# First attention layer: memory matrices without zero blocks, read and updated by small row- and column-tiled matmuls

### Which function is being tuned?

```python
x = x + _L0_attn_a_ref(_layernorm(x, axis=-1), ...)      # x: 16 x 512 x 128, float32
...
HEADS, DIM_HEAD, SEG = 16, 64, 32
def step(carry, inp):                                    # one segment, for all sequences and heads
    mem, z = carry
    q_s, k_s, v_s, qn_s, kn_s = inp                      # q_s and k_s with rope, qn_s and kn_s without
    scores = jnp.einsum('bhnd,bhmd->bhnm', q_s, k_s) * SCALE
    scores = jnp.where(mask, scores, -jnp.inf)
    sdpa = jnp.einsum('bhnm,bhmd->bhnd', jax.nn.softmax(scores, axis=-1), v_s)
    sq = elu1(qn_s)
    num = jnp.einsum('bhnk,bhkv->bhnv', sq, mem)
    den = jnp.einsum('bhnk,bhk->bhn', sq, z)[..., None]
    out = beta * (num / (den + 1e-06)) + (1.0 - beta) * sdpa
    sk = elu1(kn_s)
    prev_v = jnp.einsum('bhnk,bhkv->bhnv', sk, mem) / jnp.einsum('bhnk,bhk->bhn', sk, z)[..., None]
    mem = mem + jnp.einsum('bhnk,bhnv->bhkv', sk, v_s - prev_v)
    z = z + sk.sum(axis=2)
    return ((mem, z), out)
...
out = o @ w_out
```

### What was edited?

The memory is kept as 64 x 65 blocks per head and sequence with no zeros: heads 0 to 7 lie in rows 0 to 63, heads 8 to 15 in rows 64 to 127, and the columns of the weights of q and k, and the rows of the output weights, are loaded in that pairing. A read is now one matmul per head and sequence (64 rows, 32 columns of TensorE), an update one per head and sequence (32 rows, 64 columns). `ubd` and the three copies that filled it are gone, GpSimd writes `u` itself; the memory additions are two per tile on 128 rows instead of eight on 64. The output multiplication on VectorE is cut in two. The order changes too: the projection of k comes behind `attend` on TensorE and its relus behind the copy of `attend`'s result on ScalarE; `output` and `add_x` come ahead of the updates.

```diff
@@ tiles
-        mem = sb("a_mem", [P, NG, HP, BG, 2 * MC])
-        ubd = sb("a_ubd", [P, BG, HA, MC])
+        mem = sb("a_mem", [P, NG, 2, BG, HP // 2, MC])
+        u = sb("a_u", [P, HA, MC])
...
-        UPDATE_BANKS = (6, 4, 4, 6)
+        UPDATE_BANK = 4
@@ sync
-            for dst, src in ((idf, ident), (maskf, seg_mask), (wq, w_qkv)):
+            for dst, src in ((idf, ident), (maskf, seg_mask), (wq[:, 2 * INNER:], w_qkv[:, 2 * INNER:])):
                 sp.dma_start(dst[:], src).then_inc(s_const, 16)
+            for i in range(2):
+                for a in range(2):
+                    c = i * INNER + a * HP * DA
+                    sp.dma_start(wq[:, i * INNER:(i + 1) * INNER].rearrange("p (h a d) -> p a h d", a=2, d=DA)[:, a],
+                                 w_qkv[:, c:c + HP * DA].rearrange("p (h d) -> p h d", d=DA)).then_inc(s_const, 16)
...
@@ vector
-            def spread_u(t):
-                dve.wait_ge(s_u, t + 1)
-                for b in (0, 1):
-                    rows = slice(SEG * b, SEG * (b + 1))
-                    last = nc.vector.tensor_copy(ubd[rows, b, :, 0:DA], heads(pv_[rows, :]))
-                last.then_inc(s_ubd01, 1)
-
...
                 dve.wait_ge(s_dq, t * 3 + 3)
-                read_by(4, dq[:, 2, :], on[:]).then_inc(s_on, 1)
+                for a in range(2):
+                    last = nc.vector.tensor_tensor(on[:].rearrange("p (q j a d) -> p a q j d", q=2, a=2, d=DA)[:, a], mem_read(4)[:, 2 * a:2 * a + 2, :, 0:DA],
+                                                   dq[:, 2, a * HP:(a + 1) * HP].rearrange("p (q j) -> p q j", q=2).unsqueeze(3).broadcast_to([P, 2, HP // 2, DA]), ALU.mult)
+                last.then_inc(s_on, 1)
 
             def add_mem(t, g, half_):
-                for k in (2 * half_, 2 * half_ + 1):
-                    dve.wait_ge(s_dm, t * 4 + (k + 1))
-                    for a in range(2):
-                        rows = slice(DA * a, DA * (a + 1))
-                        m = mem[rows, g, 2 * k:2 * k + 2, :, a * MC:(a + 1) * MC]
-                        b0 = UPDATE_BANKS[k]
-                        last = nc.vector.tensor_tensor(m, ps[rows, b0:b0 + 2, 0:BG * MC].rearrange("p h (b m) -> p h b m", m=MC), m,
-                                                       ALU.add)
-                    last.then_inc(s_mem, 1)
+                m = mem[:, g, half_].rearrange("p b j m -> p b (j m)")
+                dve.wait_ge(s_dm, t * 2 + (half_ + 1))
+                nc.vector.tensor_tensor(m, ps[:, UPDATE_BANK:UPDATE_BANK + BG, 0:HP // 2 * MC], m, ALU.add).then_inc(s_mem, 1)
...
                 transpose_p(t)
-                spread_u(t)
                 rope_products(0, sn, tn)
                 rope_products(1, sn, tn)
+                add_x(t, g, s)
                 add_mem(t, g, 0)
-                add_x(t, g, s)
                 add_mem(t, g, 1)
@@ gpsimd
-                nc.gpsimd.tensor_tensor(pv_[:], v[:, g % 2, :], pv_[:], ALU.subtract).then_inc(s_u, 1)
-                pool.wait_ge(s_u, t + 1)
-                pool.nop(nofuse=True)
-                rows = slice(3 * SEG, P)
-                nc.gpsimd.tensor_copy(ubd[rows, 3, :, 0:DA], heads(pv_[rows, :])).then_inc(s_ubd3, 1)
-                pool.wait_ge(s_ubd3, t + 1)
+                nc.gpsimd.tensor_tensor(u[:, :, 0:DA], heads(v[:, g % 2, :]), heads(pv_[:]), ALU.subtract).then_inc(s_u, 1)
@@ scalar
-            def spread_u(t):
-                act.wait_ge(s_u, t + 1)
-                rows = slice(2 * SEG, 3 * SEG)
-                nc.scalar.activation(ubd[rows, 2, :, 0:DA], heads(pv_[rows, :]), ACT.Copy).then_inc(s_ubd2, 1)
...
             def both(t, g, s, tn, gn, sn, ahead):
                 keep_v(tn, gn % 2)
                 relus(0, tn, gn % 2)
+                keep_oT(t)
                 relus(1, tn, gn % 2)
-                spread_u(t)
-                keep_oT(t)
                 negative_exp(0, tn)
                 negative_exp(1, tn)
                 keep_ropes(tn)
@@ tensor
             def read_memory(i, t, g, b0, sem_):
                 for hp in range(HP):
+                    q, j = hp // 4, hp % 4
                     for b in range(BG):
-                        rows = slice(SEG * b, SEG * (b + 1))
-                        last = nc.tensor.matmul(ps[rows, b0 + hp // 2, (hp % 2) * 2 * MC:(hp % 2 + 1) * 2 * MC],
-                                                sT[:, i, hp, rows], mem[:, g, hp, b, :],
-                                                start=(hp % 2 == 0), stop=True, skip_group_check=True)
+                        toks = slice(SEG * b, SEG * (b + 1))
+                        for a in range(2):
+                            dims = slice(DA * a, DA * (a + 1))
+                            last = nc.tensor.matmul(ps[toks, b0 + 2 * a + q, j * MC:(j + 1) * MC],
+                                                    sT[dims, i, hp, toks], mem[dims, g, q, b, j, :], start=True, stop=True)
                 last.then_inc(sem_, 1)
...
-            def update(t, g, half_, tv=None):
+            def update(t, g, half_):
                 if half_ == 0:
-                    pe.wait_ge(s_ubd01, t + 1)
-                    pe.wait_ge(s_ubd2, t + 1)
-                    pe.wait_ge(s_ubd3, t + 1)
-                    if tv is not None:
-                        pe.wait_ge(s_vc, tv + 1)
-                for k in (2 * half_, 2 * half_ + 1):
-                    if k == 1:
-                        output(t)
-                    if half_:
-                        pe.wait_ge(s_mem, t * 4 + 2)
-                        pe.wait_ge(s_x1, t + 2)
-                    for hp in (2 * k, 2 * k + 1):
-                        for a in range(2):
-                            h = 2 * hp + a
-                            last = nc.tensor.matmul(ps[DA * a:DA * (a + 1), UPDATE_BANKS[k] + hp % 2, 0:BG * MC], sk[:, g % 2, h * DA:(h + 1) * DA],
-                                                    ubd[:, :, h, :], start=True, stop=True)
-                    last.then_inc(s_dm, 1)
+                    pe.wait_ge(s_u, t + 1)
+                    pe.wait_ge(s_x1, t + 2)
+                else:
+                    pe.wait_ge(s_mem, t * 2 + 1)
+                for j in range(HP // 2):
+                    for a in range(2):
+                        hp = half_ * (HP // 2) + j
+                        for b in range(BG):
+                            toks = slice(SEG * b, SEG * (b + 1))
+                            last = nc.tensor.matmul(ps[DA * a:DA * (a + 1), UPDATE_BANK + b, j * MC:(j + 1) * MC],
+                                                    sk[toks, g % 2, (2 * hp + a) * DA:(2 * hp + a + 1) * DA], u[toks, a * HP + hp, :], start=True, stop=True)
+                last.then_inc(s_dm, 1)
...
                 project_v(tn)
                 pe.wait_ge(s_tk, t + 1)
-                project_qk(tn)
+                project_q(tn)
                 attend(t, g)
-                update(t, g, 0, tn)
+                project_k(tn)
+                output(t)
                 transpose_rope(0, tn)
+                pe.wait_ge(s_vc, tn + 1)
+                update(t, g, 0)
                 transpose_rope(1, tn)
                 update(t, g, 1)
```

More of the change, by code:

```diff
@@ L113, in attn_a_layer @@
         s_S, s_mx, s_sub, s_pe, s_sum, s_prs, s_pn, s_pT = (sem(f"a_{n}_s") for n in ("S", "mx", "sub", "pe", "sum", "prs", "pn", "pT"))
-        s_prev, s_rdk, s_tk, s_u, s_ubd01, s_ubd2, s_ubd3 = (sem(f"a_{n}_s") for n in ("prev", "rdk", "tk", "u", "ubd01", "ubd2", "ubd3"))
+        s_prev, s_rdk, s_tk, s_u = (sem(f"a_{n}_s") for n in ("prev", "rdk", "tk", "u"))
         s_num, s_dq, s_on = (sem(f"a_{n}_s") for n in ("num", "dq", "on"))
@@ L132, in read_by @@
         def read_by(b0, scale, out):
-            return nc.vector.tensor_tensor(out.rearrange("p (b c m) -> p b c m", b=4, c=4), mem_read(b0)[:, :, :, 0:DA],
+            return nc.vector.tensor_tensor(out, mem_read(b0)[:, :, :, 0:DA],
                                            scale.rearrange("p (b c) -> p b c", b=4).unsqueeze(3).broadcast_to([P, 4, 4, DA]), ALU.mult)
-        UPDATE_BANKS = (6, 4, 4, 6)
+        UPDATE_BANK = 4
         def by_head(ap, n):
@@ L144, in clear_memory @@
             ns.memset(mem[:, gs], 0.0).then_inc(s_clear[half_], 1)
-            for a in range(2):
-                eng.wait_ge(s_clear[half_], a + 1)
-                ns.memset(mem[DA * a:DA * (a + 1), gs, :, :, (a + 1) * MC - 1:(a + 1) * MC].rearrange("p g h b m -> p (g h b) m"),
-                          1e-6).then_inc(s_clear[half_], 1)
+            eng.wait_ge(s_clear[half_], 1)
+            ns.memset(mem[:, gs, :, :, :, DA:MC].rearrange("p g q b j m -> p (g q b j) m"), 1e-6).then_inc(s_clear[half_], 1)
         block = ctx.enter_context(nc.Block())
@@ L184, in _ @@
                 sp.dma_start(dst[:], src).then_inc(s_late, 16)
-            sp.dma_start(wo[:], w_out.rearrange("(h p) d -> p h d", p=P)).then_inc(s_late, 16)
+            for a in range(2):
```

(37 more changed lines are left out.)

### What does the profiler show before the change?

The page is one execution under the profiler, slowest core; times in us unless marked ns, Lnnn a source line. Parts: engine busy times, 40 slices in busy tenths (PEclk is TensorE's granted clock), DMA queues, the critical chain, the costliest instruction groups (busy, mean ns, idle before and its releaser), DMA issues. The chain is left out here.

```text
span 3001.2 us, 73907 instructions
## 1 busy us (share of the span) xinstructions
PE 2662.8 (89%) x29889; PEld 1741.8 (58%) x29889; DVE 2272.2 (76%) x3983; ACT 1675.6 (56%) x2307; POOL 1130.2 (38%) x794
## 2 busy tenths in 40 slices
PE   5999999999999999999999579999999999999977
PEld 3666666666666666666666345555555555555543
DVE  5888888888888888888888467666677766666653
ACT  3555555555555555555555145555555555555554
POOL 5555555555555555555555111111111111111110
PEclk9999999999999999999999789999999999999988
DMA  1000000000000000000000300000000000000000
GB/s 51 7 7 5 7 7 7 7 7 7 7 7 7 7 7 7 7 5 7 7 7 5 90 9 20 18 18 18 18 15 18 18 18 18 18 18 18 19 5 8
DMA packets 54196, 41.99 MB, mean 14 GB/s; under 512 B 2987, under 2 KB 47574, under 8 KB 53846
## 3 DMA queue, kind: packets, MB, share of 16 engines
q1 hardware_dynamic: 53974, 38.48, 4.4%
HBM read 29.29 MB, written 8.39 MB: 13 GB/s over the span
## 5 line engine op out<-in xcount | busy, mean ns | idle before, releaser
L312 DVE TENSOR_TENSOR a_mem<-a_ps,a_mem 64x520 f32<-64x520 f32 x512 | 356.0, 695 | 124.6 <-PE a_ps L584 119.3
L1092 DVE TENSOR_REDUCE b_nm<-b_ps 128x2 f32<-128x1024 f32 (+6 forms) x432 | 394.6, 944 | 52.7 <-PE b_ps L1399 48.0
L379 POOL TENSOR_TENSOR a_rc<-a_rc,a_rn 128x1024 f32<-128x1024 f32 x128 | 301.1, 2373 | 247.5 <-DVE a_rn L254 247.4
L1265 ACT ACTIVATE b_PT<-b_ps 128x512 f32<-128x512 f32 (+1 forms) x768 | 351.7, 530 | 69.8 <-PE b_ps L1443 68.2
L534 PE MATMUL a_ps<-a_wqkv,a_xnT 128*128 128x512 f32 x768 | 349.3, 604 | 29.4 <-DVE a_on L133 28.7
L549 PE MATMUL a_ps<-a_mem,a_sT 128*32 128x130 f32 x8192 | 254.3, 277 | 69.4 <-issue 39.0
L584 PE MATMUL a_ps<-a_ubd,a_sk 128*64 128x260 f32 x2048 | 268.4, 391 | 35.1 <-issue 31.7
L549 PEld LDWEIGHTS a_ps<-a_mem,a_sT 128*32 128x32 f32 x8192 | 225.2, 111 | 92.8 <-issue 92.6
L1396 PE MATMUL b_ps<-b_KT,b_QT 128*128 128x512 bf16 (+3 forms) x1024 | 231.2, 306 | 36.2 <-DVE b_nm L1092 19.3
L1440 PE MATMUL b_ps<-b_QT,b_KT 128*128 128x512 bf16 (+3 forms) x1024 | 242.8, 307 | 20.3 <-DVE b_nm L1092 13.3
L534 PEld LDWEIGHTS a_ps<-a_wqkv,a_xnT 128*128 128x128 f32 x768 | 141.2, 191 | 201.8 <-issue 137.4
(11 more groups left out here) (167 smaller groups left out, 5729.7 us busy)
## 6 DMA issues: line engine op xcount, KB each, us to landing
b_w<-in_L_ffn_w_dram SPq DMA_DIRECT2D x64, 256.0 KB, 2.9
a_xin<-in_L_attn_a_x_dram SPq DMA_DIRECT2D x64, 64.0 KB
x_dram<-a_xout SPq DMA_DIRECT2D x64, 64.0 KB
out_dram<-b_x SPq DMA_DIRECT2D x16, 256.0 KB, 2.3
a_wqkv<-in_L_attn_a_w_qkv_dram SPq DMA_DIRECT2D x1, 1536.0 KB, 7.3
b_QT<-b_mT SPq DMA_DIRECT2D x64, 12.0 KB
a_cos<-in_rope_cos_a_dram SPq DMA_DIRECT2D x1, 512.0 KB, 8.1
a_sin<-in_rope_sin_a_dram SPq DMA_DIRECT2D x1, 512.0 KB, 8.3
```

Source lines behind the costliest of these rows:

```text
L312: last = nc.vector.tensor_tensor(m, ps[rows, b0:b0 + 2, 0:BG * MC].rearrange("p h (b m) -> p h b m", m=MC), m, ALU.add)
L379: nc.gpsimd.tensor_tensor(rc[:, i, :], rc[:, i, :], rn[:, i, :], ALU.add).then_inc((s_qr, s_kr)[i], 1)
L1092: nc.vector.tensor_reduce(nm[:, 0, c, h:h + nh].rearrange("p (b h) -> p b h", b=banks), S, AX.X, ALU.max, negate=True).then_inc(s_Sc, 1)
L1265: nc.scalar.activation(PT[:, h // HG % 2, h % HG, PT_AT[k]:PT_AT[k] + w], ps[:, head_bank(n_), 0:w], ACT.Exp, scale=float(DB) ** -0.5).the ...
```

### How fast was the old version?

| what | time |
|---|---|
| median of three runs | 3007.27 us |
| span of the profiled execution (its own time is not listed apart from the three runs) | 3001.2 us |
| TensorE matmul busy, whole span | 2662.8 us (89%) |
| VectorE, ScalarE, GpSimd busy, whole span | 2272.2, 1675.6, 1130.2 us |
| mean granted TensorE clock, of full speed | 0.979 |
| two projections begin that are one tile apart, by the rope product behind them (419.47 and 444.70) | 25.23 us |
| ScalarE: one relu of a projection (two for q, two for k) | 1.03 us |
| VectorE: rope products of q or of k (1.22 us and two of 0.69) | 2.5 us |
| VectorE: two copies into `ubd` per tile | 1.82 us |
| VectorE: eight additions to the memory per tile | 0.695 us each |

### What was predicted before the run?

A loop through all engines, lengthened by k's projection behind `attend`, was taken to bound the kernel: 26.5 us a tile, 27 with slow small reads; 1.3 us more on 63 tiles, about 85 us, gives 3090 us, between 3040 and 3135.

### What happened to the run time?

The edit cost 12.1% of the run time.

The changed kernel takes 3370.22 us (median of four runs, 3367.85 to 3375.32) against 3006.53 us before (now of four runs): a ratio of 1.1214, 95% interval 1.1198 to 1.123. It is 364 us slower, all of it in the changed layer; the prediction was 3090 us, between 3040 and 3135.

A forecast was written before the change was run, and what follows sets the result against it.

The forecast's parts named there:

- the order of TensorE's work: First attention layer: k's projection behind `attend` decides the tile's length, 1.3 us more on 63 tiles, about 85 us.
- the sum for that branch: Projections' start to k's rope sum: v and q, attend, k, relus, rope products, rope sum; 15.4 us where 13.5 stood.
- v and q: Projections of v and q at the start of the branch: 3.6 us.
- The path behind the scores: Softmax and memory read behind the scores: stays at about 6.2 us, with the output multiplication cut in two.
- 3.0 us for `attend`: `attend` on TensorE, now ahead of k's projection: 3.0 us of the 15.4 us.
- reads at the rate of the score matmuls: Memory reads as small matmuls on TensorE: at the scores' 1.10 us for 64, at most 2.2 us a read.
- The prediction's other case: Small matmuls of reads and updates "at half the rate": half of 2.2 us a read and of 2.2 us for both updates.
- The sum of the order itself: k projected behind `attend`: rope sum after 15.4 us instead of 13.5, scores near 20.3 instead of 19.0, loop 26.5 us.
- its terms up to the scores: Rope sum at 15.4 us, then transposes 1.2, kT copy 2.0, mask and scores 1.5: scores end near 20.3 us.
- the 24.6 of 25.2 us: First attention layer before the change: one tile takes 25.2 us, TensorE busy for 24.6 us of it.
- The other side: Small matmuls at twice the scores' rate and slack in k's branch: tile 24.5 us, 2950 us; faster had chance 0.15.

### Why was the prediction wrong?

**The main cause is the order of TensorE's work, and it was named but priced far too low.** The prediction said that k projected behind `attend` lengthens the branch of k (project, relu, rope, sum, transposes, scores, softmax, memory read, next projection), which closes into a loop from tile to tile, and put this at about 85 us. That the order decides is so: with k projected ahead of `attend` again and nothing else undone, the changed kernel took 3139.28 us, 231 of the 364 us less. With the value matmuls of `attend` by turns as well it took 3055.59 us, another 84 us less. These two account for 315 of the 364 us.

**The step that failed is the sum for that branch.** From the start of the projections to the end of k's rope sum it gave 15.4 us; in a traced tile it took 17.4 us. `attend` took 1.4 us more than its term there, and v and q, with the clock half in part, 4.5 us instead of 3.6. The path behind the scores was wrong too, 7.0 us instead of 6.2.

**The first term that failed: 3.0 us for `attend`.** It was taken from the kernel before as if `attend` were unchanged. The new pairing of heads had turned its loop: eight heads for one half of TensorE's columns and then eight for the other, instead of by turns. The same 32 instructions took 3.33 instead of 1.97 us, 1.36 us straight on the branch. The diff shows it, since h // HP stands in it where h % 2 stood, but what that does to neighbours was not read. Putting the turns back alone took 134 us off the changed kernel (3235.73 us). In traced tiles the instructions for the two halves, by turns, start in pairs 6 or 7 ns apart, about one pair every 109 ns; for one half alone a single instruction starts every 109 ns. The Trainium skill, "TensorEngine Tiling (Array Packing)", section Key Properties, says that different tiles can run weight loads and matmuls in parallel. The trace agrees for the pairs by turns.

**The second: every term was taken at the full clock.** The kernel before has it in nearly the whole layer (half clock 0.1 us a tile), so its rows hide the price of a wait. The longer branch makes TensorE wait 2.1 us ahead of the first update, and in the tile traced the granted clock is then 0.5 for the next 6.8 us. Over the layer it is half for 9.2 us of 31.6 us: the transposes of k took 1.90 us on average instead of 1.04, the projections of v and q 4.62 instead of 3.70. With the waits around the first update filled by useless matmuls the changed kernel took 3266.24 us, 104 us less, and the half clock fell to 3.1 us a tile. A delay of the branch is thus paid more than once: with the order put back, the half clock fell to 3.6 us by itself. So the gains of single edits overlap: the order took 231 us and the turns 134 us alone, but both together 315 us.

**The third: reads at the rate of the score matmuls, 2.2 us each at most.** While they run they do better: 256 matmul instructions in 3.6 us at the mixed clock, 1.8 us a read. (The prediction's other case, half of 2.2 us, would need twice that rate, not half of it, as it says.) But 2.5 us of waits stand inside the two reads of a tile, 0.5 us before the change, so that they take 6.0 us from end to end. These waits lie on the loop, which the prediction left out when it kept the path behind the scores at 6.2 us: TensorE is still in the second read when the output multiplication ends, so the projections begin 1.0 us behind it on average, where they began 0.07 us behind it. In the kernel before, the reads split into twice as many instructions of half the columns cost 68 us, so many small instructions cost by themselves.

**The sum of the order itself held.** Put into the kernel before, the order alone ended the rope sum of k 1.74 us later (forecast 1.9), and the 34 of its 63 tiles that had the full clock took 26.4 to 27.1 us (forecast 26.5). Yet that kernel took 3152.36 us, 150 us more than before, not 85: in the other tiles the clock was half for 3.4 or 6.8 us, and they took 28.0 to 31.7 us. Two numbers of the forecast were slightly off: its terms up to the scores add up to 20.1 us, not 20.3, and the 24.6 of 25.2 us for which it had TensorE busy count overlapping groups twice (the profile has 23.5 us).

**What of the gain came true.** The updates fell from 4.2 to 1.8 us at full clock, VectorE's work by 312 us, and with order and turns both put back 22 of 63 tiles took less than 24.7 us where about 25.1 us stood. It was given back in the tiles in which the loop jumps back to its start, every fourth, and in those next in turn. In the profiled execution, 61 us longer than the profiled one before, the 15 tiles with the jump's place grew from 26.9 to 30.5 us on average (53 us), the 16 next in turn from 25.2 to 27.2 us (33 us), and the 32 others shrank by 17 us in all.

**What stays open.** That the waits in the reads are for instructions is argued, not isolated, since no run takes the loading of instructions away. The traces speak for it. In the kernel before, such a wait stands in each of the 14 tiles in which the loop jumps back (2.8 us on average) and in no other; the tile at the same place in the loop's last pass, which doesn't jump, has none and took 25.1 us instead of 27.1. In the changed kernel 108 of 109 such waits end 1.2 to 1.8 us behind the landing of a 16 KB instruction packet, where only 9 in 100 evenly spaced moments of the layer lie so, and the packets went from 207 to 319. About half of their time there comes without a jump: 1.1 to 2.9 us a tile on average at the other three places, 6.2 us in the tiles that jump.

**The other side did not occur.** It was priced at 2950 us, with TensorE's work as the only limit and slack in the branch. The branch had none: the order alone, which ended k's rope sum 1.74 us later, made the tiles at full clock 1.6 us longer.

### What carries over to other kernels?

Before a kernel's unchanged lines are priced from its old rows, read the order in which the new loop issues them: neighbours on one half of TensorE's columns, and a projection that feeds a long branch through four engines, made 315 of the 364 us here. Where TensorE has no idle time before, price a new wait of 2 us on it at more than 2 us, since the work behind it may run at half the clock, as it did here. And count instructions, not only columns, where matmuls get smaller: twice as many for the same columns cost 68 us here.

### What did the runs show of the hardware?

- Eight-fold tiled matmuls of 65 columns are quick: 64 instructions of an update (32 rows, 64 columns each) in 0.91 us at full clock, 14 ns from one to the next on average, against 1.97 us for 16 instructions of 260 columns before.
- 32 value matmul instructions on 64 columns each: 1.97 us when neighbours alternate between the halves, 3.33 us when they do not; 276 ns for one in both cases, so that the mean of one instruction doesn't show it.
- A TensorE that stood still for 2.1 us had a granted clock of 0.5 in the 6.8 us behind it; filled with useless matmuls, the same stretch had the full clock and the kernel was 104 us faster. It is not so behind every wait: the transposes of k were at half clock in 62 of 63 tiles of the changed kernel, and in 22 of 63 with the order alone, where the wait ahead of them was 1.85 us.
- Instructions come in packets of 16 KB, about 1.1 us each: 207 before, 319 after (lines of the two profile pages below). In the reads, 512 instructions with their weight loads, TensorE waited 2.5 us a tile. The Trainium skill, "Runtime: NRT & Kernel Launch", section Instruction fetch mechanics, says that blocks of 16 KiB are fetched ahead and that crossing a boundary is mostly hidden. If the waits in the reads are for instructions, as their place behind the packets suggests, it is not hidden there.
- TensorE waited 2.8 us in the reads behind each of the loop's 14 jumps back, and not where the loop ended, in the kernel before; the tiles that hold the jump's place took 26.9 us on average before and 34.9 us after, the other three 25.2 and 30.6 us. The Trainium skill, in the same section, says that a jump to code outside the window forces a fetch. The trace agrees, as far as a wait of that length at the jump and nowhere else shows it.

```profile
q8 instruction: 207, 3.39, 0.5%
```

```profile
q8 instruction: 319, 5.23, 0.7%
```
